# Six waits among the first gathers, the first x0g load moved to SyncE, and no bridging matmuls, in a recommendation-tower kernel

### Which function is being tuned?

```python
x0 = xk = stack([tbl_f[ids[:, f]] for f in range(32)])          # (1024, 32, 16)
for W in (W0, W1, W2):                                          # W: (32, hk, 64)
    xk = relu(einsum('bmd,bhd,mhk->bkd', x0, xk, W))
    outs.append(sum(xk, axis=2))
h = concatenate(outs + [dense_ctx], axis=1)                     # (1024, 208)
y = relu(relu(h @ W_top1 + b_top1) @ W_top2 + b_top2) @ W_top3  # (1024, 1)
```

### What does the change do?

GpSimd issues the 26 gathers behind the first 8 one by one, and before six of them it waits: before 15, 22 and 25 for VectorE's 1st, 4th and 7th group of products, before 19 and 30 for the placed outputs of layer 0 of step 0 and of step 1, before 27 for those of layer 1 of step 0. SyncE instead of ScalarE issues the first x0g load, ahead of the first tiles. TensorE's bridging matmuls (three before layer 0 of step 0, two behind it), which wrote to banks that are overwritten later, are gone, and with them its wait for the stored rows.

```diff
 GATHERED_FIRST = 34
+PRODUCTS_AT = {15: 1, 22: 4, 25: 7}
+SPREAD_AT = {19: (0, 4), 27: (1, 4), 30: (0, 8)}
...
             def load_x0g(s):
                 sp.wait_ge(scratch_out[s % 2], 32 * (s // 2 + 1))
-
-                sp.wait_ge(x0g_placed, s)
-                sp.wait_ge(squared, s)
-                sp.dma_start(x0g[:, 0:width(s)], x0g_rows(s)).then_inc(x0g_in, 16)
+                if s > 0:
+
+                    sp.wait_ge(x0g_placed, s)
+                    sp.wait_ge(squared, s)
+                rows = bass.AP(x0_rows.tensor, rows_at(s),
+                               [[width(s), FIELDS], [QUART * width(s), QUART], [1, width(s)]])
+                sp.dma_start(x0g[:, 0:width(s)], rows).then_inc(x0g_in, 16)
...
             store_rows(0)
-            sp.wait_ge(scratch_out[0], 32)
+            load_x0g(0)
             for s in range(STEPS):
                 load_tiles(s)
...
             pool.wait_ge(rows_done, 2)
-            gather(GATHERED_FIRST - GATHERS_OF[0])
+            for n in range(GATHERS_OF[0], GATHERED_FIRST):
+                if n in PRODUCTS_AT:
+                    pool.wait_ge(products, PRODUCTS_AT[n])
+                if n in SPREAD_AT:
+                    l, halves = SPREAD_AT[n]
+                    pool.wait_ge(spread_done[l], halves)
+                gather(1)
...
-            act.wait_ge(scratch_out[0], 32)
-            act.dma_start(x0g[:, 0:width(0)], x0g_rows(0)).then_inc(x0g_in, 16)
             place_x0g(0)
...
-            def keep_going(x, count):
-
-                for _ in range(count):
-                    pe.matmul(y_bank(x)[0:MAPS, :], w1_sb[:, 0, :], w2_sb[:, 0:HALF // MAPS, :], start=True, stop=True)
-
...
-            pe.wait_ge(scratch_out[0], 32)
-            keep_going((0, 0), 3)
             layer0(0)
-            keep_going((0, 1), 2)
```

More of the change, by code:

```diff
@@ L290, in cin_tower_kernel @@
         stored = sem("stored")
-        def x0g_rows(s):
-            return bass.AP(x0_rows.tensor, rows_at(s), [[width(s), FIELDS], [QUART * width(s), QUART], [1, width(s)]])
         def y_bank(x):
```

### What did one profiled run look like?

One profiled execution on the slowest core, in us unless ns is written; L12 is line 12 of the kernel. 1 busy time (PEld: TensorE's weight loads), 2 busy tenths in 40 slices (PEclk: granted clock), 3 DMA queues, 4 the chain that ended last, 5 costly groups with the idle time before them and its releaser, 6 DMA issues.

```text
span 631.9 us, 9296 instructions
## 1 busy us (share of the span) xinstructions
PE 570.5 (90%) x2814; PEld 217.5 (34%) x2814; DVE 545.2 (86%) x333; ACT 412.0 (65%) x2362; POOL 478.4 (76%) x361
## 2 busy tenths in 40 slices
PE   0605979879999999999999999999999999999988
PEld 0103435223433333333434343334333343434334
DVE  0106959798999999999999999999999999989863
ACT  0101737197885968687869779586878786878632
POOL 6770438668798889798888889888979888885832
PEclk9955979979999999999999999999999999999999
DMA  3784921865867676878777595768587777767100
GB/s 98 254 336 163 374 68 41 292 265 202 326 238 282 234 294 237 304 277 310 269 284 300 183 348 208 289 220 330 207 306 270 305 272 282 265 260 285 77 0 1
DMA packets 35379, 150.98 MB, mean 239 GB/s; under 512 B 7896, under 2 KB 15648, under 8 KB 19456
## 3 DMA queue, kind: packets, MB, share of 16 engines
q1 hardware_dynamic: 26976, 148.00, 61.1%
q0 software_dynamic: 8192, 2.11, 3.7%
q10 hardware_dynamic: 160, 0.27, 0.1%
HBM read 147.20 MB, written 3.15 MB: 238 GB/s over the span
## 4 chain that ended last, share of the span: by engine, by line
PE 85%; issue 6%; another core or an unknown queue 5%; DVE 2%; ACT 1%; DMA 1%; POOL 0%; POOLq 0%; DVEq 0%
PE y_ps L647 80%; DVE prod L413 2%; PE x0g_ps L717 2%; PE x0g_ps L707 1%; PE x0g_ps L708 1%; DMA x0g<-x_rows 1%; PE x0g_ps L722 1%; ACT x_ps L517 0%; POOL pool_prod L387 0%; PE x0g_ps L746 0%; DVE z L447 0%; PE x0g_ps L735 0%; PE x_ps L753 0%; ACT x0g_ps L501 0%
## 5 line engine op out<-in xcount | busy, mean ns | idle before, releaser
L413 DVE TENSOR_TENSOR prod<-x0bc,x_ps 128x2048 f32<-128x2048 f32 (+2 forms) x270 | 461.2, 1781 | 47.5 <-ACT x_ps L517 38.7
L647 PE MATMUL y_ps<-prod,w_sb 128*64 128x512 f32 (+1 forms) x1772 | 388.6, 575 | 36.0 <-DVE prod L413 33.2
L373 POOL DMA_INDIRECT emb<-table,row_sb x256 | 244.7, 956 | 69.3 <-issue 64.3
L387 POOL TENSOR_TENSOR pool_prod<-x0bc,x_sb 128x1024 f32<-128x1024 f32 (+1 forms) x101 | 233.5, 2321 | 72.0 <-ACT x_sb L542 67.0
L647 PEld LDWEIGHTS y_ps<-prod,w_sb 128*64 128x64 f32 x1772 | 130.1, 139 | 266.2 <-issue 209.3
L517 ACT ACTIVATE x_ps<-y_ps 64x512 f32<-64x512 f32 (+1 forms) x136 | 74.1, 545 | 142.0 <-PE y_ps L647 94.5
L647 PE MATMUL y_ps<-pool_prod,w_sb 128*64 128x512 f32 (+1 forms) x404 | 103.4, 582 | 2.3 <-issue 2.0
L551 ACT ACTIVATE spare<-relu 128x16 f32<-128x16 f32 x480 | 95.6, 209 | 4.0 <-issue 4.0
L551 ACT ACTIVATION_READ_ACCUMULATOR spare<-relu 128x1 f32 x480 | 93.0, 195 | 2.9 <-issue 2.8
L413 DVE TENSOR_TENSOR prod<-x0bc,x0g_ps 128x2048 f32<-128x2048 f32 (+1 forms) x34 | 72.6, 2157 | 20.8 <-ACT x0g_ps L501 12.9
L524 ACT ACTIVATE relu<-y_ps 128x16 f32<-128x16 f32 x480 | 78.9, 284 | 16.9 <-PE y_ps L647 16.9
(11 more groups left out here) (44 smaller groups left out, 122.5 us busy)
## 6 DMA issues: line engine op xcount, KB each, us to landing
x0bc<-x_rows SPq DMA_DIRECT2D x124, 1024.0 KB
x0g<-x_rows SPq DMA_DIRECT2D x15, 512.0 KB
emb<-table,row_sb POOLq DMA_INDIRECT x256
x0bc<-x_rows SPq DMA_DIRECT2D x8, 512.0 KB
x_rows<-emb SPq DMA_DIRECT2D x15, 128.0 KB
x_rows<-emb SPq DMA_DIRECT2D x17, 64.0 KB
w_sb<-w SPq DMA_DIRECT2D x2, 512.0 KB
wt_sb<-wt SPq DMA_DIRECT2D x1, 512.0 KB
```

The lines of the kernel that those rows point to most:

```text
L373: pool.indirect_dma_start(emb[:, turn, DIM * n:DIM * (n + 1)], None, table, bass.IndirectOffsetOnAxis(row_sb[:, at:at + 1], 0)).then_inc(g ...
L387: pool.tensor_tensor(pool_prod[:, n % POOL_RING, 0:width(s)], x0bc[:, tile_columns(s, j)], x[:, 0:width(s)], ALU.mult).then_inc(pool_produ ...
L413: made = dve.tensor_tensor(out, left, right, ALU.mult)
L647: made = pe.matmul(ps[MAPS * h:MAPS * (h + 1), 0:half(s)], w, moving[:, half(s) * h:half(s) * (h + 1)], start=first, stop=final)
```

### How fast was the old version?

| what | value |
|---|---|
| time, median of 3 runs (lowest to highest) | 629.87 us (625.86 to 634.79) |
| the profiled execution: time, span | 633.69 us, 631.9 us |
| TensorE, VectorE, ScalarE, GpSimd busy in the span | 570.5, 545.2, 412.0, 478.4 us |
| TensorE's clock by slices of 15.8 us, the first six | 1.00, 1.00, 0.55, 0.58, 1.00, 0.78 |
| TensorE, VectorE, ScalarE busy in 31.6 to 47.4 us | 0, 0, 0 us |
| DMA share in 31.6 to 47.4 us | 0.89 |

### Did it help?

The kernel now needs 2.0% less time.

The changed kernel takes 618.38 us (median of 10 runs, 614.99 to 623.45); the kernel before, run beside it, 632.13 us (10 runs, 625.86 to 634.79). The medians lie 13.75 us apart; the ratio is 0.9804, with a 95% interval of 0.976 to 0.9848, so the kernel is faster beyond the noise, while it stays open whether by more than 2%. Medians, ranges and ratios here leave out one slow execution (625.32 us, 1.5% above the fastest of the kernel in which GpSimd's own work is the break). The profiled execution took 619.23 us, its span is 617.4 us (633.69 and 631.9 us before).

A forecast was written before the change was run, and what follows sets the result against it. TensorE was taken to bound most of the span (570.5 of 631.9 us busy), with the change acting in the first 50 us. The sum was 629.9 - 24.9 + 5 = 610; the forecast was 611 us, range 602 to 635.

The forecast's parts named there:

- the idle 24.9 us on the chain: Step 0's layer 0: gap between TensorE's last matmul (27.52) and ScalarE's placement (52.43); up to 24.9 us come free.
- the wait hung on the gathers: Step 0's layer 0: if the stall hangs on GpSimd's gathers, ScalarE is released a few us after 27.5.
- the saving pause at gather 19: GpSimd's stream of gathers pauses at about 27.6 us, just when ScalarE waits for step 0's layer 0.
- Its rival: ScalarE still released near 52.4, step 2's rows over 25 us later, about 643 us; slower by over 2%: chance 0.12.
- the bridging matmuls for worthless: TensorE's bridging matmuls, 1.88 us after layer 0, end while nothing waits on TensorE, so they carry nothing.
- moving the first load: Start of the kernel: SyncE issuing x0g first moves 1 us at most.
- a gain of over 2%: Whole kernel: faster by over 2%, chance 0.60.
- 5 us off the 24.9: Step 2's rows: pauses make the 34 gathers end later and transfers follow, costing 5 us.
- near 50: End of the 34 gathers that step 2's rows need: near 50 us instead of 46.

### Why was the prediction right, and which term was mis-sized?

**What made the kernel faster.** While GpSimd streams gathers without a break, TensorE's signals reach the engines that wait for them late, by up to 24.9 us here, and the six waits break the stream. Before the change TensorE's matmuls of step 0's layer 0 ended at 27.52 us and ScalarE, which waited for nothing else, placed their outputs at 52.43 us; the last of the 34 gathers had ended at 46.02. With the change the placement came at 28.15 us, and the time fell from 632.13 to 618.38 us. With the six waits alone the kernel took 618.85 us; with everything but the waits 627.6 us, and its first placement stayed at 50.78 us. With a 2.4 us multiplication on GpSimd before gathers 15 and 19 instead of the waits, the placement came at 27.18 us and the time was 621.23 us. So the gain belongs to the breaks between gathers, not to the order that the waits impose nor to the other two parts of the change.

**Point by point.** The prediction read the idle 24.9 us on the chain as the one thing that the change could reach, and supposed that the wait hung on the gathers, without being able to show it. That held. It placed the saving pause at gather 19, near 27.6 us, and did not list the wait before gather 15. In the changed kernel that wait made the break (2.38 us) behind which ScalarE was released at 28.15 us, before gather 19's turn; with the waits alone, where the break before gather 15 was 2.25 us, ScalarE was released only at 31.34 us, in the stop at gather 19, as the prediction had it. That one of two pauses would do was not foreseen, so the 24.3 us came in part by luck. Its rival, that ScalarE is released near 52 us whatever GpSimd does, would by its estimate, for which it gives no sum, have cost about 643 us; no run with breaks in the stream shows it. It held the bridging matmuls for worthless and moving the first load for 1 us at most; alone, without the waits, they are worth 0.4% together (interval of the ratio 0.9928 to 0.9987), about 2.7 us, and with the waits nothing that shows. The range of 602 to 635 us also held the old kernel's time, so the time alone says little for the mechanism; the runs with and without the breaks do. The prediction gave a gain of over 2% a chance of 0.60; the interval leaves open whether the gain is that large.

**The term that was off.** It took 5 us off the 24.9 for gathers that end later and said 610, with 611 as the likeliest time. The profile shows 13.3 us given back by step 2's layer 0: the first placement was 24.3 us earlier, the first product of step 2's layer 0 only 11.0 us (78.59 against 89.61). The reason is the step that the prediction left out: if streams of gathers hold TensorE's signals, they do so for every handoff, not for the first one alone. In the changed kernel the gathers from 24.75 to 40.75 us, broken only by 0.47 and 1.43 us, stop VectorE twice in step 0's layer 1, which takes 17.2 us instead of 9.2. That delays the output for which gather 27 waits, and the last of the 34 gathers ends at 59.16 instead of 46.02 us (the prediction said near 50). Where gathers 19 to 33 were held until that layer was done, it ran in 9.30 us without a stop, and VectorE then stopped for 7.30 and 4.55 us in and behind the 15 unbroken gathers, with the kernel at 620.2 us. The cost follows the gathers wherever they are put, as long as they are put in a row.

**How the wait should be read.** "Remote" named no cause, but the rows around it did: VectorE's second product ended at 26.38 us and TensorE began on it at 26.44, in the midst of the same gathers. Signals from VectorE to TensorE came through at once; TensorE's own did not. The Trainium skill, "Perfetto Trace Analysis", in its summary of the profiler window per engine type, says that a TensorE row ends at an estimated end and leaves the propagation of the semaphore out. This trace agrees in so far as a row that ended at 27.52 us was followed by a release at 52.43.

The traces also keep most of the times at which a semaphore was raised, and there the late signal can be seen itself. In a quiet stretch of the kernel before, the count of products that TensorE has used rises 0.03 us after the end of its matmul (62.10 and 62.13 us). The count that ScalarE waited for rose at 52.41 us, for a matmul whose row ends at 27.52. In the changed kernel the count rose four times from 42.69 to 42.97 us, about 0.1 us apart, for groups of matmuls whose rows end at 33.53 to 40.31 us, and VectorE's second stop ended with it, at 42.78. A group's eight matmuls took about 1.1 us (26.44 to 27.52 in step 0's layer 0 before), so four groups did not run within those 0.3 us: the signals had queued, and it was not the matmuls that ran late. VectorE's and GpSimd's counts show no such delay: in the first 95 us of all six traces none rises more than 0.15 us behind an instruction that can have raised it.

**What stays open.** Which part of a gather holds the signals (its descriptors, its small transfers or its own signals) was not tried, nor whether the recording of the traces has a part in it. It is not known how long a break must be: in the changed kernel one of 2.38 us was enough for a signal 3 us later; with the waits alone one of 2.25 us was not enough for a signal 2 us later; and 1.43 us at 37.1 to 38.5 us did not end VectorE's waiting (its next product began at 42.78 us, 2.0 us behind the last gather of that stretch). The gathers of later steps, eight in a row, are left as they were: in nearly every step of the changed kernel a count of TensorE's still rises 2.3 to 3.2 us after its matmul, as at 221.24 us, 2.0 us behind the last gather of a stream (219.25). What that costs was not tried. In the two profiled executions the change is 14.5 us ahead at the end and 11.0 at step 2; the 3.5 us between lie within what the six traces spread over that stretch (538.8 to 542.6 us), and are not put down to the waits.

### What carries over to other kernels?

Where GpSimd issues many indirect DMAs in a row, look at the handoffs from TensorE during them and behind them, and let the gathers alternate with other GpSimd work or with waits. When a long idle time ends in a release that the profile cannot name, compare its end with the end of every stream that runs through it, also of those engines that share no data with it. And when a mechanism is found for one stall, apply it to all later places that have the same condition before the gain is summed.

### What did the runs show of the hardware that was not expected?

GpSimd kept its pace of one gather per 1.25 us throughout; the engines that waited for TensorE paid. TensorE itself also went slowly near the end of such streams. Its timeline in the changed kernel, with the gathers of the next stream running from 63.14 to 75.39 us:

```profile
67.97 2.36 PE L654 MATMUL y_ps<-prod,w_sb 128*64 128x256 f32 x15
71.39 0.38 PE L654 MATMUL y_ps<-prod,w_sb 128*64 128x256 f32 x1 [1.06 <-issue]
72.82 0.38 PE L654 MATMUL y_ps<-pool_prod,w_sb 128*64 128x256 f32 x1 [1.05 <-issue]
74.25 0.38 PE L654 MATMUL y_ps<-pool_prod,w_sb 128*64 128x256 f32 x1 [1.05 <-issue]
75.66 0.59 PE L654 MATMUL y_ps<-pool_prod,w_sb 128*64 128x256 f32 x1 [1.04 <-issue]
77.79 0.58 PE L654 MATMUL y_ps<-pool_prod,w_sb 128*64 128x256 f32 x1 [1.54 <-issue]
77.81 3.13 PE L654 MATMUL y_ps<-prod,w_sb 128*64 128x256 f32 x12
```

Fifteen matmuls take 2.36 us; then, about 7 us into the stream, one comes each 1.4 us, though it waits for nothing that the profile shows, and 2.4 us behind the last gather the pace is back. The kernel before has the like at 82 to 89 us, one each 0.7 to 1.4 us, with its gathers of 74.61 to 86.83 us.

ScalarE was held up too, in work that waits for no other engine. Its timeline in the changed kernel, with gathers from 50.71 to 59.16 and from 63.14 to 75.39 us:

```profile
56.99 0.20 ACT L561 ACTIVATE spare<-relu 128x16 f32<-128x16 f32 x1
57.80 0.20 ACT L561 ACTIVATION_READ_ACCUMULATOR spare<-relu 128x1 f32 x1 [0.60 <-issue]
...
59.27 0.20 ACT L561 ACTIVATION_READ_ACCUMULATOR spare<-relu 128x1 f32 x1 [0.53 <-issue]
...
76.34 1.03 ACT L511 ACTIVATE x0g_ps<-x0g 128x1024 f32<-128x1024 f32 x1 [6.21 <-issue]
```

Up to 56.99 us one of these short instructions starts each 0.1 us; from 57.80 on there are idle times of 0.3 to 0.6 us among them. At 76.34 us ScalarE begins to place step 2's x0g after 6.21 us of idling, though the last recorded landing of that data is at 64.21 us; this is 1.0 us behind the last gather. Its counts rise late as well: those of its rows that end by 70.13 us come up to 74.93 us. So the streams reach ScalarE beside TensorE, and how much of the time behind step 1 each of the two costs is not separated.

The Trainium skill, "SBUF — State Buffer", in the part on who interferes with whom, says that TensorE and ScalarE never wait on anyone for their ports to SBUF, and that only VectorE and GpSimd block each other. These runs do not contradict it for the ports, but show that gathers on GpSimd can hold up TensorE and ScalarE in another way: the measured 24.9 us between TensorE's last matmul and the release are not in that list.
